# Router columns in the shared experts' products, and half of a scan's decay matrix kept in PSUM

## What was changed

The router's 8 columns, which already lie behind the shared gate and up columns in SBUF, become part of each shared pair's product (264 columns a tile, one PSUM bank a tile, two sets of two banks), and the separate routing stage goes: turns of later pairs, top-two, ranking and placing move into the steps of the shared pairs. All eight shared pairs now come first in both mixtures. In the scan, Exp of heads 4 to 7 writes back to PSUM bank 1, mixing reads it there, and the next segments wait for mixing before they write that bank; the normalisation in front of the scan moves from VectorE to ScalarE, as scale and bias.

```diff
+STAGE_AT = {2: range(0, 4), 6: range(4, 8), 7: range(8, 12), 8: range(12, 14), 9: range(14, 16)}
...
-    if f:
-        return d[:4] + q + d[4:]
-    return d[:4] + [job for k in range(4) for job in q[2 * k:2 * k + 2] + d[4 + k:5 + k]] + q[8:]
+    return d + q
...
-            return r % 2 if F is FFN[0] else 5 + r % 2
-
-        def router_bank(F, r):
-            return 6 + r % 2 if F is FFN[0] else 4 + 3 * (r % 2)
+            return r % 2 if F is FFN[0] or r >= 2 else 5 + 2 * r
+
+        def shared_bank(r, j):
+            return 2 + 4 * (r % 2) + j
...
+            if d is not None:
+                b = shared_bank(d, 0)
+                return n, banks[:, b:b + 2, half * I:half * I + I]
...
+                pool.tensor_scalar(gneg[:], gmv[:, :, 0], -1.0, None, ALU.mult).then_inc(S.var, 1)
+                pool.wait_ge(S.var, 2 * g + 2)
                 pool.tensor_tensor(grstd[:], gve[:], half_neg[:], ALU.pow).then_inc(S.rstd, 1)
+                pool.wait_ge(S.rstd, 2 * g + 1)
+                pool.tensor_tensor(gshift[:], gneg[:], grstd[:], ALU.mult).then_inc(S.rstd, 1)
...
+            def g_normal(g):
+                act.wait_ge(S.rstd, 2 * (g + 1))
+                if g:
+                    act.wait_ge(S.nT, 2 * g)
+                else:
+                    act.wait_ge(scattered[0][1], 16 * TOPK * tiles_of[1])
+                for j in range(G):
+                    act.activation(gxn[:, j, :], x[:, G * g + j, :], ACT.Identity, scale=grstd[:, j:j + 1],
+                                   bias=gshift[:, j:j + 1]).then_inc(S.xn, 1)
...
-                for half in range(2):
-                    act.activation(M[:, t % 2, half * 4:half * 4 + 4, :], bank[half][:].rearrange("p (h n) -> p h n", h=4),
-                                   ACT.Exp).then_inc(S.exp, 1)
+                act.activation(M[:, t % 2, 0:4, :], bank[0][:].rearrange("p (h n) -> p h n", h=4), ACT.Exp).then_inc(S.exp, 1)
+                act.activation(bank[1][:], bank[1][:], ACT.Exp).then_inc(S.exp, 1)
...
-                    if f == 0 and i < 2:
-                        split_hi(7 + i)
+                    if f == 0 and i < E:
+                        split_hi(i + 1)
                     if i < end:
                         silu(F, i)
+                    if i in (0, 1):
+                        normal(F, 2 + i)
                     if 1 <= i <= end:
                         h_hi(F, i - 1)
-                    if i == 0:
-                        tanh_top(F, 2)
-                    if i < 2:
-                        for t in (8 + 2 * i, 9 + 2 * i):
-                            stage_rows(f, t)
-                    if i in (2, 3):
-                        for t in (8 + 2 * i, 9 + 2 * i):
-                            stage_rows(f, t)
+                    if i - 1 in RANK_AT:
+                        tanh_top(F, RANK_AT.index(i - 1))
+                    for t in STAGE_AT.get(i, ()):
+                        stage_rows(f, t)
+                    if i + 2 < SHP:
+                        r_hi(F, i + 2)
                     if 3 <= i and order[i - 3][0] == "slot":
...
-            def route(F, r):
-
-                dve.wait_ge(F.router, r + 1)
-                first = SPLIT[0][batch_of(2 * r)][0]
+            def route(F, d):
+
+                first = SPLIT[0][batch_of(2 * d)][0]
                 for j in range(2):
-                    dve.max(top[:, 2 * r + j, :], bank[router_bank(F, r)][:, j * E:(j + 1) * E]).then_inc(F.route, 1)
+                    dve.max(top[:, 2 * d + j, :], bank[shared_bank(d, j)][:, CG:CG + E]).then_inc(F.route, 1)
                 for j in range(2):
-                    dve.wait_ge(F.route, 4 * r + j + 1)
-                    dve.max_index(topi[:, 2 * r + j - first, :], top[:, 2 * r + j, :], bank[router_bank(F, r)][:, j * E:(j + 1) * E]).then_inc(F.route, 1)
+                    dve.wait_ge(F.route, 4 * d + j + 1)
+                    dve.max_index(topi[:, 2 * d + j - first, :], top[:, 2 * d + j, :], bank[shared_bank(d, j)][:, CG:CG + E]).then_inc(F.route, 1)
...
+                if job(F, i)[0] is not None:
+                    route(F, job(F, i)[0])
                 n, src = gate_up_part(F, i, 1)
                 dve.tensor_tensor(hid[:, i % 2, 0:n, :], src, sil[:, i % 2, 0:n, :], ALU.mult).then_inc(F.hidden, 1)
...
                     hs = slice(4 * half, 4 * half + 4)
-                    dve.tensor_tensor(M[:, t % 2, hs, :], M[:, t % 2, hs, :], cbm[:].unsqueeze(1).broadcast_to([P, 4, P]),
+                    decayed = bank[1][:].rearrange("p (h n) -> p h n", h=4) if half else M[:, t % 2, hs, :]
+                    dve.tensor_tensor(M[:, t % 2, hs, :], decayed, cbm[:].unsqueeze(1).broadcast_to([P, 4, P]),
                                       ALU.mult).then_inc(S.M, 1)
...
-                    if f == 0 and i < 2:
-                        split_lo(7 + i)
+                    if f == 0 and i < E:
+                        split_lo(i + 1)
+                    if f == 0 and i == 0:
+                        ln_stats(F, 3)
                     if i < end:
                         hidden(F, i)
+                    if i in RANK_AT:
+                        rank(F, RANK_AT.index(i))
                     if 1 <= i <= end:
                         h_lo(F, i - 1)
-                    if i == 1:
-                        place(F, 2)
+                    if i - 1 in RANK_AT:
+                        place(F, RANK_AT.index(i - 1))
+                    if i + 2 < SHP:
+                        r_lo(F, i + 2)
...
-                if q is not None:
+                if q is None:
+                    pe.wait_ge(F.kept, d + 1)
+                else:
                     pe.wait_ge(F.xlo, q + 1)
                 if i >= 2:
                     pe.wait_ge(F.hidden, i - 1)
                 for j in range(n):
-                    c0 = j * CG
-                    cols = slice(0, CG) if q is None else bass.ds(of[j] + CG + E, CG)
+                    to = bank[2 + i % 2][:, j * CG:j * CG + CG] if q is not None else bank[shared_bank(d, j)][:, 0:CG + E]
+                    cols = slice(0, CG + E) if q is None else bass.ds(of[j] + CG + E, CG)
                     for k in range(KD):
                         lhs = [a[d][:, j, k, :] for a in keptT] if q is None else [a[:, q % 2, j, k, :] for a in (xTh, xTl)]
-                        ins = product(bank[2 + i % 2][:, c0:c0 + CG], lhs, (w1h[:, k, cols], w1l[:, k, cols]), k == 0, k == KD - 1)
+                        ins = product(to, lhs, (w1h[:, k, cols], w1l[:, k, cols]), k == 0, k == KD - 1)
                 ins.then_inc(F.gate_up, 1)
...
-                    reuse(half, S.exp, 2 * t + half + 1)
+                    reuse(half, S.M if half else S.exp, 2 * t + half + 1)
...
-                    if i == 0:
-                        prefix(F, 2)
+                    if i - 1 in RANK_AT:
+                        prefix(F, RANK_AT.index(i - 1))
                     if 1 <= i <= end:
                         h_turn(F, i - 1)
+                    if i + 2 < SHP:
+                        r_turn(F, i + 2)
                     if i + 2 < end and order[i + 2][0] == "slot":
```

More of the change, by code:

```diff
@@ L160, in macaron_kernel @@
         gst, gmv = sb("gst", [P, G, 6]), sb("gmv", [P, G, 2])
-        gve, grstd = sb("gve", [P, G]), sb("grstd", [P, G])
+        gve, grstd, gneg, gshift = (sb(name, [P, G]) for name in ("gve", "grstd", "gneg", "gshift"))
         gxn = sb("gxn", [P, G, D])
@@ L314, in out_bank @@
         def out_bank(t):
-            return 7 if t < T - 3 else 1
+            return 7 if t < T - 3 else 6
         def turn_bank(F, r):
-            return r % 2 if F is FFN[0] else 5 + r % 2
-        def router_bank(F, r):
-            return 6 + r % 2 if F is FFN[0] else 4 + 3 * (r % 2)
+            return r % 2 if F is FFN[0] or r >= 2 else 5 + 2 * r
+        def shared_bank(r, j):
+            return 2 + 4 * (r % 2) + j
         def of_tile(stage, t, first=0, last=T - 1):
@@ L349, in gate_up_part @@
         def gate_up_part(F, i, half):
-            n = pair_size(F, i)
+            n, d = pair_size(F, i), job(F, i)[0]
+            if d is not None:
+                b = shared_bank(d, 0)
+                return n, banks[:, b:b + 2, half * I:half * I + I]
             return n, bank[2 + i % 2][:].rearrange("p (j c n) -> p j c n", j=2, c=2)[:, 0:n, half, :]
@@ L505, in group_root @@
                 pool.tensor_scalar(gve[:], gmv[:, :, 1], EPS, None, ALU.add).then_inc(S.var, 1)
-                pool.wait_ge(S.var, g + 1)
+                pool.tensor_scalar(gneg[:], gmv[:, :, 0], -1.0, None, ALU.mult).then_inc(S.var, 1)
+                pool.wait_ge(S.var, 2 * g + 2)
                 pool.tensor_tensor(grstd[:], gve[:], half_neg[:], ALU.pow).then_inc(S.rstd, 1)
+                pool.wait_ge(S.rstd, 2 * g + 1)
+                pool.tensor_tensor(gshift[:], gneg[:], grstd[:], ALU.mult).then_inc(S.rstd, 1)
             pool.iota(iota128[:], pattern=[[P, 8]], base=0, channel_multiplier=0,
@@ L726, in tanh_top @@
```

(72 more changed lines are left out.)

## What the kernel has to compute

```python
def ffn(x):                       # x: 2048 x 256
    shared = silu(x @ shared_gate_w) * (x @ shared_up_w) @ shared_down_w
    logits = x @ router_w         # 8 columns
    top_val, top_idx = top_k(logits, 2)
    probs = zeros_like(logits).at[rows, top_idx].set(sigmoid(top_val))
    gu = einsum('etd,edf->etf', probs.T[:, :, None] * x[None], gate_up_w)
    gate, up = split(gu, 2)       # 128 each
    return shared + einsum('eti,eid->etd', silu(gate) * up, down_w).sum(0)

x = x + 0.5 * ffn(layernorm(x))
x = x + scan(layernorm(x))        # in: product, causal conv of 4 taps, silu
                                  # Lmat = exp(segsum(A)); Y_diag = (C B^T * Lmat) X; gate, rmsnorm, out: product
x = x + 0.5 * ffn(layernorm(x))
```

## Where the time went without the edit

| what | value |
|---|---|
| time, median of 3 (lowest, highest) | 533.49 us (532.54, 534.12) |
| the profiled execution's own time | 532.73 us |
| its span on the core | 530.9 us |
| mean granted TensorE clock | 0.887 |
| busy: TensorE (PE) | 448.7 us, 85% |
| busy: VectorE (DVE) | 363.4 us, 68% |
| busy: ScalarE (ACT) | 285.2 us, 54% |
| busy: GpSimd (POOL) | 279.0 us, 53% |

### One profiled run, no edit

The page is one execution under the profiler, slowest core; times in us unless marked ns, Lnnn a source line. Parts: engine busy times, 40 slices in busy tenths (PEclk is TensorE's granted clock), DMA queues, the critical chain, the costliest instruction groups (busy, mean ns, idle before and its releaser), DMA issues.

```text
span 530.9 us, 9835 instructions
## 1 busy us (share of the span) xinstructions
PE 448.7 (85%) x2960; PEld 406.1 (76%) x2960; DVE 363.4 (68%) x906; ACT 285.2 (54%) x623; POOL 279.0 (53%) x307
## 2 busy tenths in 40 slices
PE   1979999999997386999799999886688999999920
PEld 1869999998985275788688887764678899999920
DVE  4656755767587869689868998867445565557462
ACT  4655656766865126474556586325343856666500
POOL 6467760050175867386448659866242771503742
PEclk9999999999997577799779999988555899999985
DMA  8967585684354211000000000000012467777743
GB/s 276 384 215 248 170 250 151 191 257 146 111 164 135 40 20 22 0 1 2 1 1 1 1 2 0 1 2 1 1 48 90 149 209 241 234 222 213 214 119 111
DMA packets 54241, 61.63 MB, mean 116 GB/s; under 512 B 6064, under 2 KB 50352, under 8 KB 54192
## 3 DMA queue, kind: packets, MB, share of 16 engines
q1 hardware_dynamic: 32384, 30.19, 18.0%
q0 software_dynamic: 6912, 16.79, 11.2%
q10 hardware_dynamic: 14896, 14.03, 8.4%
HBM read 29.67 MB, written 31.33 MB: 115 GB/s over the span
## 4 chain that ended last, share of the span: by engine, by line
PE 58%; DVE 24%; issue 6%; ACT 5%; POOL 4%; DMA 2%; POOLq 0%; ACTq 0%; DVEq 0%
PE bank L1475 15%; PE bank L1476 13%; PE bank L1477 13%; DVE M L1266 5%; PE bank L1537 4%; PE bank L1686 3%; PE bank L1561 3%; DVE arena L1236 2%; DVE bc L1236 1%; DMA arena<-solved,pos 1%; PE bank L1701 1%; DVE x L1334 1%; ACT arena L742 1%; DVE x L1336 1%; DVE dtq L1191 1%
## 5 line engine op out<-in xcount | busy, mean ns | idle before, releaser
L495 POOL DMA_INDIRECT arena<-solved,pos x40 | 38.7, 968 | 72.0 <-DMA solved<-dtxD 36.0
L1058 DVE TENSOR_TENSOR M<-bank,dtxD 128x256 f32<-128x256 f32 (+1 forms) x72 | 29.6, 412 | 56.1 <-ACT dtxD L681 56.0
L1475 PE MATMUL bank<-w1h,rh 128*128 x212 | 60.4, 285 | 1.4 <-issue 1.2
L1477 PE MATMUL bank<-w1h,rl 128*128 x212 | 59.7, 281 | 0.0
L1476 PE MATMUL bank<-w1l,rh 128*128 x212 | 59.6, 281 | 0.0
L681 ACT ACTIVATE dtxD<-bank 128x256 f32<-128x256 f32 (+1 forms) x72 | 27.0, 375 | 55.9 <-PE bank L1477 55.5
L1475 PE MATMUL bank<-w2h,yTh 128*128 (+1 forms) x138 | 45.5, 330 | 3.7 <-DVE x L1071 2.6
L1236 DVE SCALAR_TENSOR_TENSOR arena<-bank,cw,arena 128x510 f32<-128x510 f32 (+2 forms) x48 | 35.7, 746 | 11.3 <-ACT arena L767 10.2
L1266 DVE TENSOR_TENSOR M<-M,cbm 128x512 f32<-128x512 f32 x32 | 42.1, 1356 | 1.7 <-ACT M L823 1.7
L1047 DVE TENSOR_TENSOR rl<-bank,rh 128x512 fp32r<-128x512 f32 (+1 forms) x56 | 37.1, 662 | 8.4 <-ACT rh L701 6.2
L1475 PEld LDWEIGHTS bank<-w1h,rh 128*128 128x128 f32 x212 | 39.8, 188 | 2.9 <-issue 2.7
(11 more groups left out here) (210 smaller groups left out, 1497.5 us busy)
## 6 DMA issues: line engine op xcount, KB each, us to landing
M<-sent SPq DMA_DIRECT2D x50, 256.0 KB, 3.2
solved<-dtxD ACTq DMA_DIRECT2D x50, 256.0 KB, 2.6
sent<-zero SPq DMA_DIRECT2D x2, 1920.0 KB, 10.3
sent<-zero SPq DMA_DIRECT2D x1, 2944.0 KB, 12.5
x<-u_dram SPq DMA_DIRECT2D x4, 512.0 KB, 5.5
arena<-wg_up_dram SPq DMA_DIRECT2D x8, 256.0 KB, 4.9
out_dram<-x SPq DMA_DIRECT2D x16, 128.0 KB, 2.1
arena<-w_in_t_dram SPq DMA_DIRECT2D x4, 264.0 KB, 3.6
```

Source lines behind the costliest of these rows:

```text
L495: pool.indirect_dma_start(out=yt[f][t][:, k, :], **rows).then_inc(gathered[t % 8], 16)
L1475: pe.matmul(out_ap, lhs[0], rhs[0], start=first, stop=False)
L1477: return pe.matmul(out_ap, lhs[1], rhs[0], start=False, stop=last)
```

## On the chip

The edit saved 5.9% of the run time.

The changed kernel takes 500.2 us (median of 4 runs, 497.35 to 504.08), the kernel before 533.01 us beside it; the ratio is 0.9408, with a 95% interval of 0.9316 to 0.95. Executions of the kernel before took 523.5 to 534.1 us (mean granted clock 0.908 in the fastest, 0.881 in one of 533.8 us), so a difference of 2 or 3 us between two kernels says little here.

A forecast was written before the change was run, and what follows sets the result against it. TensorE was taken to set the pace inside the two feed-forward stages. From 533.5 us, gains of 17 us (first stage), 9 us (second stage) and 3 us (scan) gave 504.5, say 505 us, range 488 to 522 us.

The forecast's parts named there:

- First mixture: First feed-forward stage: eight shared steps ending near 52 us and four shared pairs gone from behind gain 17 to 20 us.
- Eight steps of 4.5 us each: First stage: shared steps, with VectorE's routing ahead of each product, run from about 15 us to near 52 us.
- The four shared pairs gone from between the slot pairs: First stage: shared pairs that ran between the slots, about 2.5 us each, no longer lengthen the time behind.
- Second mixture: Second feed-forward stage: 9 us gained, with slower steps at granted clock 0.50 and last slot pairs losing their cover.
- the half clock that was to last through the shared steps: Second stage: routing at granted clock 0.50 slows steps; lasting half clock was part of the 540 us case, slower 0.05.
- shared pairs that covered gathers: Second stage: its last slot pairs lose the shared pairs that covered their gathers, within the 9 us gain.
- Scan: Scan: 11 and 6 us less VectorE work, but segment sums wait for bank 1; 3 us gained.
- 17 us of VectorE work taken off: Scan: 11 us from the half product reading PSUM and 6 us from normalisation leaving VectorE.
- TensorE's wait for bank 1: Scan: next segment sums wait until the product is made; 3 us on each of 16 tiles in the 540 us case.
- 1356 ns from SBUF, 682 ns from PSUM: Scan: times of VectorE's half product by where it reads, giving 11 us less VectorE work.
- A pair's twelve: Both feed-forward stages: twelve 8-column router matmuls per pair of tiles, 0.2 us apart, 2.4 us; 38 us over sixteen pairs.

## Afterwards

### Why the prediction was right in sum, and wrong in its parts

**The main cause.** Routing is no longer a stage of its own. Before, the second mixture's eight router products and four shared pairs took 51.4 us up to the first slot product, at a granted clock of 0.60 (TensorE waited up to 4.6 us for VectorE between two routers); now the router's columns and all eight shared pairs take 35.6 us at 0.95. In the first mixture it is 55.4 us to the first slot product instead of 61.8 us, with four more shared pairs in it; there too TensorE's matmuls had the lengths of half clock for 46 us (10.1 to 56.0 us) and now have them for 17 us up to the first slot product. With the changed mixtures and the old scan the kernel took 510.6 us against 532.6 us: 22 of the 32 us. With the 8-column matmuls issued a second time it took 512.2 us instead of 500.2 us, so about 12 us of the 22 are TensorE time of these matmuls; the other 10 us go with the overlap of routing and shared pairs and the shorter time at half clock, and what each of these two is worth was not measured. All eight shared pairs first, with the router in its own stage, changed nothing that can be told (530.8 us, ratio 0.9978, 0.9922 to 1.0035).

**Predicted 505 us (488 to 522), measured 500.2 us.** The sum was three gains, of which the first came out too large and the third too small; that the sum met the time to 5 us is the luck of these two errors.

- *First mixture, predicted 17 to 20 us, measured 10.3 us.* The sum had two terms. Eight steps of 4.5 us each were to end near 52 us; they took 5.3 us each and ended at 55.4 us (42.3 us from the first shared product to the first slot product). The prediction named the price, VectorE's routing work ahead of the product that each step needs, and set it too low: VectorE is busy 34.4 of these 42.3 us, TensorE 30.9. The four shared pairs gone from between the slot pairs, at about 2.5 us each, were to give another 10 us; from the first slot product to the scan's first segment sums it was 3.9 us (104.7 us against 108.6). The price of a pair was right: with the order of the jobs alone changed, this stretch took 98.0 us, 10.6 us less. What the prediction put at nothing is that the folded routing reaches into this stretch, where TensorE's waits add up to 9.7 us, against 5.4 us with the order alone: VectorE ranks the third batch at 55.0 us and places it from 60.3 to 63.2 us, while slot pairs already run, and TensorE waits 0.7 us for that and 1.6 us just behind it. The rest of the 6.7 us by which the stretch is longer than with the order alone was not assigned; TensorE's first 3 us in it are again at half clock.
- *Second mixture, predicted 9 us, measured 9.9 us.* The size was right, the reasons only in part. The time is saved in the routing, as forecast, but the half clock that was to last through the shared steps did not: the granted clock was 0.95 up to the first slot product. The slot pairs took 84.2 instead of 77.8 us; by the order alone they took 76.7 us, so this loss is not that of shared pairs that covered gathers, as the prediction had it. The first slot pairs here too run while the third batch is placed; the loss was not worked out further.
- *Scan, predicted 3 us, measured 15.2 us between the two profiles and 10.4 us between medians (500.2 against 510.6 us with both scan edits undone).* This term was mis-sized most. The prediction counted 17 us of VectorE work taken off (measured: VectorE's busy time from the first segment sums to the last y_sum fell from 159.1 to 141.4 us, 17.7 us) and then took nearly all of it back for TensorE's wait for bank 1. That wait was 2.3 us in the whole scan. What the work bought lies in three places: 8.3 us in the second of the groups of four tiles (42.7 instead of 51.0 us), 4.5 us in the last three tiles (18.3 instead of 22.8), 2.6 us ahead of the first y_sum; the two other groups changed by 1 us or less. In the second group TensorE had waited 2.9 us for VectorE and behind it ran at half clock, by its matmuls' lengths from 257.6 to 271.0 us. Half of that and the wait make 9.6 us at most, an estimate, beside the 8.3 us measured.

The trace before shows this second group (TensorE, start and length in us, what ended the wait):

```profile
257.63 0.55 PE L1647 MATMUL bank<-dA,below 128*128 128x8 f32 x2 [2.90 <-DVE Btok L1256]
...
260.31 3.51 PE L1686 MATMUL bank<-dtxD,M 128*128 128x64 f32 x16
```

and the same y_sum after, with no wait ahead:

```profile
240.80 0.29 PE L1606 MATMUL bank<-dA,below 128*128 128x8 f32 x2
...
242.18 1.90 PE L1645 MATMUL bank<-dtxD,M 128*128 128x64 f32 x16
```

3.51 us against 1.90 us for the same sixteen matmuls is 1.2 against 2.4 GHz. The Trainium skill, "TensorE: Matmul & The Clock Gate", section "HAM oscillation — how this bites in real kernels", describes a loop in which each turn waits for a DMA and the clock falls in that wait, so that every turn starts at half clock. These traces agree in part: each of the eleven waits of 2.9 to 6.3 us at this place in the eight traces was followed by half clock, but for 3 to 4 us in some cases and about 13 us in the others. With the old scan and the new job order the second group had the same wait of 2.9 us, the clock was back during the next y_sum (2.38 us), and the group took 46.3 us. So of the 8.3 us some hang on how long the clock stays down, which differs between executions of the same scan code (189.3, 189.5 and 183.2 us).

**Two edits, one gain.** With mixing back on SBUF alone the kernel took 500.3 us, with the normalisation back on VectorE alone 501.0 us, with both 510.6 us. Once TensorE no longer waits for VectorE in it, the second group is 42.7 us with TensorE busy 42.0 us of it, and more relief for VectorE is worth little there. It is not worth nothing everywhere: with mixing from SBUF the last three tiles took 23.1 instead of 18.3 us, with the normalisation on VectorE the first group 54.7 instead of 49.9 us, and other stretches, shorter by 1 to 3 us, made up for much of it. In the old kernel the PSUM half alone measured 527.1 us, between the 523.5 and the 534.1 us that the old kernel itself takes. There a wait of 1.6 us was left in the second group and half clock followed; in the changed kernel with the normalisation on VectorE the same wait was left and the clock stayed full. Why is open.

**"1356 ns from SBUF, 682 ns from PSUM" was right as a mean and wrong as a cost.** A product from SBUF takes 657 to 693 ns in 16 of the 32 cases; the mean comes from the other 16, which take 1.0 to 5.4 us, each beside tensor operations of GpSimd. Seven of the fast ones ran beside such operations too, so what decides which product is held was not found. Before, VectorE's two products of one tile,

```profile
239.76 2.72 DVE L1266 TENSOR_TENSOR M<-M,cbm 128x512 f32<-128x512 f32 x2
```

stand beside these of GpSimd, and take 2.72 us instead of the 1.29 us that two take elsewhere:

```profile
238.95 1.29 POOL L557 TENSOR_TENSOR scratch<-scratch 128x512 f32<-128x512 f32 x1
240.32 1.61 POOL L562 TENSOR_TENSOR yz<-scratch,arena 128x512 f32<-128x512 f32 x1
241.90 1.49 POOL L582 TENSOR_TENSOR scratch<-dtxD,edec 128x512 f32<-128x512 f32 x1
```

### What to carry to other kernels

A small product that shares its left operand with a larger one belongs in its columns: it removes the matmuls (about 12 us here) and a stage whose chain of turn, copy, product and selection left TensorE waiting and at half clock (about 10 us together). What is folded in can reach into the next stage: with the third batch placed while slot pairs already ran, that stretch was 6.7 us longer than with the order alone. Before adding a second relief to an engine, look whether the first already makes another engine the limit (a group of 42.7 us with TensorE busy 42.0 us). A wait of TensorE is to be priced with the half clock behind it, not by its own length: with a wait of 2.9 us the same group took 51.0 us in one execution and 46.3 us in another, and 42.7 us without it. And windows that are compared must hold the same work, here from the y_sum of one tile to that of another.

### What the runs showed of the hardware that was not expected

- A VectorE product with one input in PSUM took 677 to 686 ns in all 16 cases; with both inputs in SBUF 660 to 6055 ns in the same execution:

```profile
L1261 DVE TENSOR_TENSOR M<-M,cbm x16: 660/714/6055, 167.7 to 332.9; 128x512 f32<-128x512 f32 x16
L1261 DVE TENSOR_TENSOR M<-bank,cbm x16: 677/680/686, 168.3 to 333.5; 128x512 f32<-128x512 f32 x16
```

  The Trainium skill, "SBUF — State Buffer", section "Who interferes with whom", says that a VectorE instruction with two SBUF inputs contends with a GpSimd instruction that reads SBUF, and one with at most one SBUF input, outside the modes that use both ports, does not; these rows agree. Beside 11 of the 16 products from PSUM a tensor operation of GpSimd ran, and none took longer than 686 ns; the product of 6055 ns stood beside three of them.
- Router matmuls of 8 columns took about 0.25 us each, 0.11 us apart, at full clock, and 0.35 us, 0.21 us apart, at half. In the second mixture before:

```profile
371.82 0.25 PE L1476 MATMUL bank<-w1l,wih 128*128 128x8 f32 x1
371.93 0.25 PE L1477 MATMUL bank<-w1h,wil 128*128 128x8 f32 x1
...
374.07 0.35 PE L1475 MATMUL bank<-w1h,wih 128*128 128x8 f32 x1
374.28 0.35 PE L1476 MATMUL bank<-w1l,wih 128*128 128x8 f32 x1
```

  In the first mixture before, the same matmuls took 354 ns although the profile lists a granted clock of 1.00 there. By their length they ran at half clock: the trace's list of clocks begins only with the first rise (56.3 us before, 17.9 us after), and a stretch ahead of it is shown as 1.00. A pair's twelve, counted as 2.4 us in the prediction, were thus priced at half clock, at which all but the first pair of the second mixture ran.
- The granted clock makes the same code differ: the old scan code took 189.3, 189.5 and 183.2 us in three executions. Behind the same wait of 2.9 us in its second group half clock lasted 13.4 us in two of them and about 3 us in the third; behind a wait of 1.6 us at that place it came in one execution and not in another.
